# Four heads' scores as four 32-row tiles, a separate operand for the shift rows, and eight units of probabilities

## The chip, the cores and the metric

The kernel runs on one core of one Trainium2 chip. The metric is device time in microseconds of one execution. A time is a median over runs, and a profile is one execution with its trace.

## The reference, cut to what matters

Two layers work on x of shape (8, 512, 128). Layer 0 is causal attention with one head of 128, a residual and a layer norm, then an int8-quantised linear layer, again with residual and layer norm. Layer 1 is attention with 16 heads of 8 channels (each of its four linear layers has a low-rank addition that is merged into the weight ahead of time), residual and layer norm, then a mixture of experts with one expert of eight per token, residual and layer norm. The change is in the attention of layer 1:

```python
q = _split_heads(_lora_linear(x, Wq, Aq, Bq), b, n)
k = _split_heads(_lora_linear(x, Wk, Ak, Bk), b, n)
v = _split_heads(_lora_linear(x, Wv, Av, Bv), b, n)
attn = jnp.einsum('bhnd,bhmd->bhnm', q, k) * SCALE
attn = jax.nn.softmax(attn, axis=-1)
out = jnp.einsum('bhnm,bhmd->bhnd', attn, v)
```

## The kernel before, in words

Batches are the outer unit of work: `batches` runs a body for batch 0 and batch 1, then a loop of two passes with two bodies each (2 and 3, 4 and 5), then batches 6 and 7. Each engine has its own program, written in this order, and semaphores join them.

**One batch of layer 1's attention.** The 16 heads are four groups of four, and the 512 keys are four tiles of 128, so there are 16 steps, v = 0 to 15. A step has two units w = 2v and 2v + 1. A unit is two heads by 128 keys by 512 queries: two matmuls on TensorE into one of three PSUM buffers `unit`, then one exponential of 128 x 1024 on ScalarE (L1481) into one of four buffers of `probs`. `outputs` (L850) multiplies the four heads' probabilities of a step with the values, in four tiles of 32 columns (L861), eight passes. The exponential of unit w waits for the outputs of two steps earlier (L1480), as its buffer of `probs` must be free.

**The scores' operands.** Each head has 8 channels of float32, split into parts so that four products of parts give the score: 4 x 8 = 32 rows. Two more rows carry a shift of the scores per query. So a head takes 34 rows, and a pair of heads lies at partitions 0 and 64 (`TWIN`) of `stack_q` and `stack_k` and is computed by two matmuls side by side (L846). The shift is needed only if a bound on the scores is large. A flag `wide` per batch tells it. In `largest` (L811) TensorE waits for the flag and for the stack's loads, reads the flag (L815), and only if it is 1 computes the largest scores in a short loop (L816 on).

**TensorE's order in a batch.** `attend` (L836) issues for each v the scores of units 2v + 1 and 2v + 2, the outputs of step v - 1, and then `between` (L886), a piece of another batch's work: at v = 1 the next batch's tokens are turned, at v = 2 its keys are projected, at v = 3 its queries (`project`, L731), at later steps output projection, values, routing and so on. After step 15 comes `largest` of the next batch and that batch's first unit of scores.

**The load of the stack.** Projected keys and queries are split by VectorE, and SP's queue stores them to memory (L462, L464) and loads them back into the stack (`load_keys` L438, `load_queries` L446): eight transfers of 256 KB, each 16 rows of 16 KB, and two small ones of zeros (L457). For batch 0 the first groups of heads go ahead in eight transfers of 64 KB and the rest follows in eight of 192 KB, for which TensorE waits at w = 8 (L841).

Of the kernel before, what the change touches and what calls it, by code (L numbers as in the profile page):

```python
# [5 lines left out]
F32 = mybir.dt.float32  # L6
# [35 lines left out]
STACK = PAIRS * HD + PARTS  # L42
TWIN = 64
HEAD_PAIRS = HEADS // 2
HIGH = 0xFFFFF000
STACK_LOADS = 2 + 2 * 2 * PARTS
# [49 lines left out]
def build(nc, a, out):  # L96
    with ExitStack() as ctx:  # L97
# [28 lines left out]
        shift_one = sb("shift_one", [PARTS, SEQ])  # L126
        shift_zero = sb("shift_zero", [PARTS, SEQ])
# [28 lines left out]
        probs = sb("probs", [P, 4, 2, SEQ])  # L156
# [28 lines left out]
        stack_q = sb("stack_q", [TWIN + STACK, 2, HEAD_PAIRS, SEQ], F32R)  # L185
        stack_k = sb("stack_k", [TWIN + STACK, 2, HEAD_PAIRS, SEQ], F32R)
        stage_q = sb("stage_q", [TWIN + PAIRS * HD, SEQ], F32R)
        stage_k = sb("stage_k", [TWIN + PAIRS * HD, SEQ], F32R)
# [123 lines left out]
        N_CONST = 14  # L312
# [33 lines left out]
        shift_step, pair_staged = sem("shift_step"), sem("pair_staged")  # L346
# [34 lines left out]
        def _(sp):  # L381
# [30 lines left out]
            for par in range(2):  # L412
                for s in range(2):
                    sp.dma_start(stack_k[TWIN * s + PAIRS * HD:TWIN * s + STACK, par, :, :].bitcast(F32),
                                 shift_one[:].unsqueeze(1).to_broadcast([PARTS, HEAD_PAIRS, SEQ])) \
                        .then_inc(stack_ones_set, 16)
# [15 lines left out]
            def load_keys(par, first, n, loaded):  # L432

                for c in range(2):
                    for s in range(2):
                        at = TWIN * s + c * PARTS * HD
                        src = parts_dram[1][par].rearrange("i (d h) n -> (i d) h n", d=HD)
                        sp.dma_start(stack_k[at:at + PARTS * HD, par, first:first + n, :].bitcast(F32),  # L438
                                     src[:, s * HEAD_PAIRS + first:s * HEAD_PAIRS + first + n, :]).then_inc(loaded, 16)

            def load_queries(par, first, n, loaded):
                for c in range(2):
                    for s in range(2):
                        at = TWIN * s + c * PARTS * HD
                        src = parts_dram[0][par, c:c + PARTS].rearrange("i (d h) n -> (i d) h n", d=HD)
                        sp.dma_start(stack_q[at:at + PARTS * HD, par, first:first + n, :].bitcast(F32),  # L446
                                     src[:, s * HEAD_PAIRS + first:s * HEAD_PAIRS + first + n, :]).then_inc(loaded, 16)

            def stack_parts(b, par):
# [3 lines left out]
                here = HPG // 2 if is_first(b) else HEAD_PAIRS  # L453
                wait_apart(sp, pv_done, GROUPS * NT * (b - 1))

                for s in range(2):
                    sp.dma_start(stack_q[TWIN * s + PAIRS * HD:TWIN * s + STACK, par, :, :].bitcast(F32),  # L457
                                 shift_zero[:].unsqueeze(1).to_broadcast([PARTS, HEAD_PAIRS, SEQ])) \
                        .then_inc(stack_loaded[par], 16)
# [9 lines left out]
                if here < HEAD_PAIRS:  # L469
                    load_keys(par, here, HEAD_PAIRS - here, late_heads_loaded)  # L470
                    load_queries(par, here, HEAD_PAIRS - here, late_heads_loaded)

            def shift_rows(b, par):
# [3 lines left out]
                with sp.If(flag == 1):  # L477
                    wait_apart(sp, stack_loaded[par], STACK_LOADS * loads(b, par))
                    if is_first(b):
                        sp.wait_ge(late_heads_loaded, 16 * (STACK_LOADS - 2))  # L480
                    with sp.Fori(0, HEAD_PAIRS) as q:
                        wait_apart(sp, max1_taken, HEADS * NT * b + 2 * NT * q + NT)
                        for stage, stack in ((stage_q, stack_q), (stage_k, stack_k)):
                            for s in range(2):
                                half = slice(TWIN * s, TWIN * s + PAIRS * HD)
                                sp.dma_start(stage[half, :].bitcast(F32),
                                             stack[half, par, bass.ds(q, 1), :].rearrange("k q n -> k (q n)").bitcast(F32)) \
                                    .then_inc(pair_staged, 16)
# [3 lines left out]
                    for s in range(2):  # L492
                        dst = stack_q[TWIN * s + PAIRS * HD:TWIN * s + STACK, par, :, :].bitcast(F32)
                        for t in range(NT):
                            src = shift_dram[t].rearrange("(q s) i n -> s i q n", s=2)[s]
                            sp.dma_start(dst[:, :, t * P:(t + 1) * P], src).then_inc(shift_loaded, 16)
                with sp.Else():
                    sp.sem_inc(pair_staged, 64 * HEAD_PAIRS)
                    sp.sem_inc(shift_stored, 16)
                    sp.sem_inc(shift_loaded, 32 * NT)  # L500
# [52 lines left out]
        def _(pe):  # L553
# [257 lines left out]
            def largest(b, par):  # L811

                pe.wait_ge(wide_ready, b + 1)
                wait_apart(pe, stack_loaded[par], STACK_LOADS * loads(b, par))
                flag = pe.value_load(wide[0:1, par:par + 1], min_val=0, max_val=1)  # L815
                with pe.If(flag == 1):  # L816
                    wait_apart(pe, exp1_done, UNITS * b)
                    with pe.Fori(0, HEAD_PAIRS) as q:
                        wait_apart(pe, pair_staged, 64 * HEAD_PAIRS * b + 64 * q + 64)
                        for s in range(2):  # L820
                            half = slice(TWIN * s, TWIN * s + PAIRS * HD)
                            for t in range(NT):

                                wait_apart(pe, max1_taken, HEADS * NT * b + 2 * NT * q + NT * s + t + 1)
                                nc.tensor.matmul(unit[t // 2][:, t % 2, :], stage_q[half, t * P:(t + 1) * P], stage_k[half, :],
                                                 start=True, stop=True, tile_position=(TWIN * s, 0)).then_inc(max1_ready, 1)
                    pe.wait_ge(max1_taken, HEADS * NT * (b + 1) + NT)
                    nc.tensor.matmul(unit[0][0:NT * HEADS, 0, 0:P], shift[:], ident[:], start=True, stop=True) \
                        .then_inc(shiftT_ready, 1)
                    pe.wait_ge(shiftT_split, b + 1)  # L830
                    pe.wait_ge(shift_loaded, 32 * NT * (b + 1))
                with pe.Else():
                    pe.sem_inc(max1_ready, HEADS * NT)
                    pe.sem_inc(shiftT_ready, 1)

            def attend(b, par):  # L836

                def scores(b, par, w):
                    g, mt, half = w // (2 * NT), (w // 2) % NT, w % 2
                    if is_first(b) and w == 2 * NT:  # L840
                        pe.wait_ge(late_heads_loaded, 16 * (STACK_LOADS - 2))  # L841
                    wait(pe, exp1_done, UNITS * b + max(w - 2, w // 2 - 1))
                    q = g * (HPG // 2) + half
                    for i in range(2):
                        rows = slice(TWIN * i, TWIN * i + STACK)
                        last = nc.tensor.matmul(unit_of(par, w)[:, i, :], stack_k[rows, par, q, mt * P:(mt + 1) * P],  # L846
                                                stack_q[rows, par, q, :], start=True, stop=True, tile_position=(TWIN * i, 0))
                    last.then_inc(s1_ready, 1)

                def outputs(b, par, v):  # L850
                    g, mt = v // NT, v % NT
                    if v == 0:
                        pe.wait_ge(v1_copied, b + 1)
                    if is_first(b) and v == 0:
                        pe.wait_ge(ffn_scaled, 2)
                    half, start, stop = g // SHARE, mt == 0 and g % SHARE == 0, mt == NT - 1 and g % SHARE == SHARE - 1
                    if start:
                        wait(pe, oT_copied, HALVES * b + half)
                    pe.wait_ge(exp1_done, UNITS * b + 2 * v + 2)
                    for j in range(HPG):  # L860
                        last = nc.tensor.matmul(pv[QUAD * j:QUAD * (j + 1), :], v1[:, par, mt, g * HPG + j, :],  # L861
                                                probs[:, (2 * v + j // 2) % 4, j % 2, :],
                                                start=start, stop=stop, tile_position=(0, QUAD * j))
                    last.then_inc(pv_done, 1)

                last_step = GROUPS * NT - 1
                if is_first(b):
# [820 lines left out]
```

## Time and profile before

| | us |
|---|---|
| runs: median (lowest to highest) | 493.2 (489.3 to 495.91) |
| the profiled execution's own time | 491.63 |
| its span | 489.7 |
| TensorE busy in the span | 414.8 (85%) |
| ScalarE busy | 318.4 (65%) |
| VectorE busy | 252.1 (51%) |
| POOL busy | 141.1 (29%) |
| mean granted clock of TensorE | 0.92 |

The span is the stretch that the trace covers, and 1.93 us of the execution's time lie around it. PE is TensorE's matmul unit, PEld its weight loads, ACT is ScalarE, DVE is VectorE, POOL is GpSimd and SP is the engine that issues transfers. A busy share is a mean over all stages; layer 1's attention reaches from 117.88 us (the first scores) to 412.88 (the last exponential) and is read batch by batch.

### The profile page before, as it was taken

What the parts mean: (1) busy time and instruction counts of PE and PEld (TensorE: products, weight loads), DVE (VectorE), ACT (ScalarE), POOL (GpSimd) and SP (SyncE); (2) the same over time, 40 slices, a digit from 0 to 9 for tenths busy, and PEclk for the clock granted to TensorE, in tenths of its full rate; (3) what the DMA queues carried; (4) which work ended last, traced back from release to release, by engine and by line L of the source; (5) the groups of instructions that cost most, each with busy time, mean ns of one, the idle gap of its engine ahead of it and who ended that gap; (6) DMA issues with size and microseconds to landing.
All of it is one profiled execution on the core that took longest, in us unless ns stands there. A gap on an engine that the chain in (4) does not pass through costs nothing. (4 is left out here: it accounts for less than half of the span.)

```text
span 489.7 us, 9075 instructions
## 1 busy us (share of the span) xinstructions
PE 414.8 (85%) x2798; PEld 205.4 (42%) x2798; DVE 252.1 (51%) x909; ACT 318.4 (65%) x433; POOL 141.1 (29%) x193
## 2 busy tenths in 40 slices
PE   5997998154898999999999999999999998408970
PEld 4786786121232244344243343244243333307960
DVE  0475776647334266466466466466465163421460
ACT  2674573003698689889889889889889996013310
POOL 7011111223002022422422522522422333430685
PEclk9999999565999799999999999999999999558995
DMA  7591000019593195295296296296196000015840
GB/s 210 121 304 36 27 0 1 1 58 179 115 168 46 50 183 75 94 181 80 93 172 88 74 171 86 76 171 86 64 171 90 9 1 25 2 36 124 223 127 29
DMA packets 36332, 47.15 MB, mean 96 GB/s; under 512 B 6512, under 2 KB 26876, under 8 KB 35272
## 3 DMA queue, kind: packets, MB, share of 16 engines
q1 hardware_dynamic: 34248, 43.64, 45.5%
q0 software_dynamic: 2048, 3.07, 1.9%
q8 instruction: 18, 0.29, 0.3%
q14 instruction: 18, 0.15, 0.2%
HBM read 28.26 MB, written 20.02 MB: 99 GB/s over the span
## 5 line engine op out<-in xcount | busy, mean ns | idle before, releaser
L1481 ACT ACTIVATE probs<-unit 128x1024 f32<-128x1024 f32 x256 | 250.4, 1030 | 50.9 <-PE unit L846 32.1
L861 PE MATMUL pv<-probs,v 128*32 128x512 f32 x1024 | 138.9, 615 | 1.3 <-ACT probs L1481 0.5
L846 PE MATMUL unit<-stack_q,stack_k 34*128 34x512 f32 x512 | 100.3, 460 | 7.6 <-issue 4.7
L846 PEld LDWEIGHTS unit<-stack_q,stack_k 34*128 34x128 f32 x512 | 41.1, 188 | 63.6 <-ACT probs L1481 39.9
L1612 POOL DMA_INDIRECT dispatch<-rows,slot x32 | 32.3, 1010 | 31.9 <-DVE slot L1280 20.1
L861 PEld LDWEIGHTS pv<-probs,v 128*32 128x32 f32 x1024 | 20.3, 108 | 46.3 <-issue 27.9
L1596 POOL TENSOR_TENSOR rstd_t<-eps_t,half_power 128x4 f32<-128x4 f32 x8 | 8.5, 1057 | 100.0 <-DVE eps_b L1201 100.0
L287 POOL TENSOR_SCALAR norm_f_eps<-norm_f_moments 128x4 f32<-128x4 f32 x8 | 1.8, 230 | 89.8 <-DVE norm_f_moments L281 89.8
L999 DVE TENSOR_REDUCE neg_max<-unit 128x1 f32<-128x128 f32 (+3 forms) x32 | 15.6, 488 | 20.7 <-PE unit L596 20.2
L1114 DVE TENSOR_SCALAR parts_k<-misc 128x512 uint32<-128x512 uint32 x8 | 5.5, 692 | 39.1 <-PE misc L731 39.1
L617 PE MATMUL unit<-probs,p0T 128*128 128x128 f32 x160 | 23.9, 280 | 0.1
L1404 ACT ACTIVATE probs<-unit,neg_max 128x128 f32<-128x128 f32 (+3 forms) x32 | 16.9, 529 | 9.5 <-DVE neg_max L999 9.3
L595 PE MATMUL unit<-probs 128*128 128x128 f32 (+3 forms) x64 | 22.5, 435 | 0.0
L1514 ACT ACTIVATE oT<-misc 128x256 f32<-128x256 f32 x8 | 3.1, 384 | 27.9 <-PE misc L947 27.9
L1410 ACT ACTIVATE p0T<-unit 128x128 f32<-128x128 f32 (+3 forms) x32 | 13.9, 434 | 11.2 <-PE unit L604 11.2
L617 PEld LDWEIGHTS unit<-probs,p0T 128*128 128x128 f32 x160 | 20.4, 191 | 1.5 <-ACT p0T L1410 1.1
L287 POOL TENSOR_SCALAR norm_a_eps<-norm_a_moments 128x4 f32<-128x4 f32 x8 | 1.8, 231 | 66.1 <-DVE norm_a_moments L281 66.1
L1195 DVE TENSOR_TENSOR xbo<-misc,xbo 128x512 f32<-128x512 f32 x8 | 5.5, 692 | 27.1 <-PE misc L776 27.1
L731 PE MATMUL misc<-x2T,w1T 128*128 128x512 f32 x30 | 17.7, 673 | 0.9 <-ACT x2T L1463 0.7
L1463 ACT ACTIVATE x2T<-misc 128x512 f32<-128x512 f32 x8 | 4.7, 593 | 20.1 <-PE misc L724 20.1
L1656 POOL DMA_INDIRECT out_x<-oT,slot_id x16 | 16.3, 1017 | 4.7 <-issue 4.4
L955 PE MATMUL unit<-oT,wi 128*128 128x256 f32 x64 | 16.7, 409 | 0.9 <-ACT oT L1514 0.9
(195 smaller groups left out, 647.6 us busy)
## 6 DMA issues: line engine op xcount, KB each, us to landing
stack_k<-parts_dram_k SPq DMA_DIRECT2D x28, 256.0 KB
stack_q<-parts_dram_q SPq DMA_DIRECT2D x28, 256.0 KB
parts_dram_k<-parts_k SPq DMA_DIRECT2D x8, 512.0 KB, 2.8
parts_dram_q<-parts_q SPq DMA_DIRECT2D x8, 512.0 KB, 2.8
dispatch<-empty_row SPq DMA_DIRECT2D x1, 2080.0 KB, 12.5
oT<-in_L_attn_x SPq DMA_DIRECT2D x8, 256.0 KB, 4.3
wi<-in_L_ffn_wi SPq DMA_DIRECT2D x8, 256.0 KB, 3.4
wo<-in_L_ffn_wo SPq DMA_DIRECT2D x8, 256.0 KB, 3.5
```

Of the source, the lines that this page charges most:

```text
L595: nc.tensor.matmul(b_s[:, t % 2, 0:n], qT0[:, par, t * P:n], xT[:, par, 0:n], start=True, stop=False)
L617: last = nc.tensor.matmul(dst, p0T[:, t % 2, m * P:(m + 1) * P], v0[:, par, m * P:(m + 1) * P], start=(m == 0), stop=(m == t))
L731: nc.tensor.matmul(misc[:] if n else work(b, 1), w1T[:, n, :], x2T[:], start=True, stop=True).then_inc(qk_ready[n], 1)
L846: last = nc.tensor.matmul(unit_of(par, w)[:, i, :], stack_k[rows, par, q, mt * P:(mt + 1) * P], stack_q[rows, par, q, :], start=True, stop ...
L861: last = nc.tensor.matmul(pv[QUAD * j:QUAD * (j + 1), :], v1[:, par, mt, g * HPG + j, :], probs[:, (2 * v + j // 2) % 4, j % 2, :], start= ...
L955: last = nc.tensor.matmul(unit[par][:, c // 2, (c % 2) * CAP:(c % 2 + 1) * CAP], wi[:, par, c * P:(c + 1) * P], slotT[:, par, :], start=Tr ...
L999: nc.vector.tensor_reduce(neg_max[:, par, t:t + 1], b_s[:, t % 2, 0:(t + 1) * P], AX.X, ALU.max, negate=True).then_inc(max0_ready, 1)
L1404: nc.scalar.activation(p0[:, t % 2, 0:n], b_s[:, t % 2, 0:n], ACT.Exp, bias=neg_max[:, par, t:t + 1], accum_out=row_sum[:, par, t:t + 1]). ...
L1410: nc.scalar.activation(p0T[:, t % 2, 0:(t + 1) * P], b_pT[:, t % 2, 0:(t + 1) * P], ACT.Copy).then_inc(p0T_copied, 1)
L1481: nc.scalar.activation(probs[:, w % 4, :, :], unit_of(par, w)[:], ACT.Exp).then_inc(exp1_done, 1)
L1612: nc.gpsimd.indirect_dma_start(dispatch, bass.IndirectOffsetOnAxis(ap=slot[:, t:t + 1].bitcast(U32), axis=0), rows[:, t, :], None, bounds_ ...
L1656: nc.gpsimd.indirect_dma_start(out_rows, bass.IndirectOffsetOnAxis(ap=slot_id[:, par, s:s + 1].bitcast(U32), axis=0), final[:, par, s, :], ...
```

## The change

- A group's four heads lie in one stack, at partitions 0, 32, 64 and 96, each with exactly 32 rows: `stack_q` and `stack_k` are [128, 2, 4, 512]. A step's scores are four matmuls, both units at once, after one wait.
- The shift rows get operands of their own, `shift_q` and `shift_k`, and are added by four more matmuls that are issued only in the wide path.
- `attend` reads the flag first. Its two branches each hold the whole batch: `largest` and the steps with shift, or the steps without. The first scores of a batch come behind the branch.
- `probs` has eight buffers (`DEPTH`), and the exponential of unit w waits for the outputs of four steps earlier.
- The stack is loaded in 16 transfers of 128 KB (for batch 0 in 16 of 32 KB and 16 of 96 KB), the zeros are not loaded any more, and the ones go into `shift_k` in four small transfers. The permuted copy of the weights puts the channels in the order (channel, head of group, group).

```diff
-HEAD_PAIRS = HEADS // 2
-STACK_LOADS = 2 + 2 * 2 * PARTS
+STACK_LOADS = 2 * 2 * HPG
+DEPTH = 8
...
-        probs = sb("probs", [P, 4, 2, SEQ])
+        probs = sb("probs", [P, DEPTH, 2, SEQ])
...
-                for c in range(2):
-                    for s in range(2):
-                        at = TWIN * s + c * PARTS * HD
-                        src = parts_dram[1][par].rearrange("i (d h) n -> (i d) h n", d=HD)
+                src = parts_dram[1][par].rearrange("i (d h) n -> (i d) h n", d=HD)
+                for j in range(HPG):
+                    for c in range(2):
+                        at = QUAD * j + c * PARTS * HD
                         sp.dma_start(stack_k[at:at + PARTS * HD, par, first:first + n, :].bitcast(F32),
-                                     src[:, s * HEAD_PAIRS + first:s * HEAD_PAIRS + first + n, :]).then_inc(loaded, 16)
+                                     src[:, j * GROUPS + first:j * GROUPS + first + n, :]).then_inc(loaded, 16)
...
-                here = HPG // 2 if is_first(b) else HEAD_PAIRS
+                here = 1 if is_first(b) else GROUPS
...
+            def scores(b, par, u, shifted):
+
+                g, mt = u // NT, u % NT
+                if is_first(b) and u == NT:
+                    pe.wait_ge(late_heads_loaded, 16 * STACK_LOADS)
+                wait(pe, exp1_done, UNITS * b + 2 * u - 1)
+                for j in range(HPG):
+                    rows = slice(QUAD * j, QUAD * (j + 1))
+                    dst = unit_of(par, 2 * u + j // 2)[:, j % 2, :]
+                    last = nc.tensor.matmul(dst, stack_k[rows, par, g, mt * P:(mt + 1) * P], stack_q[rows, par, g, :],
+                                            start=True, stop=not shifted, tile_position=(QUAD * j, 0))
+                    if not shifted and j % 2:
+                        last.then_inc(s1_ready, 1)
+                if shifted:
+                    for j in range(HPG):
+                        rows = slice(QUAD * j, QUAD * j + PARTS)
+                        dst = unit_of(par, 2 * u + j // 2)[:, j % 2, :]
+                        last = nc.tensor.matmul(dst, shift_k[rows, :], shift_q[rows, g, :],
+                                                start=False, stop=True, tile_position=(QUAD * j, 0))
+                        if j % 2:
+                            last.then_inc(s1_ready, 1)
...
+            def steps(b, par, shifted):
+                scores(b, par, 0, shifted)
+                for v in range(last_step + 1):
+                    if v < last_step:
+                        scores(b, par, v + 1, shifted)
                     if v:
                         outputs(b, par, v - 1)
                     elif not is_first(b):
                         outputs(b - 1, 1 - par, last_step)
                     between(b, par, v)
...
+            def attend(b, par):
+
+                wait_apart(pe, wide_ready, b + 1)
+                wait_apart(pe, stack_loaded[par], STACK_LOADS * loads(b, par))
+                flag = pe.value_load(wide[0:1, par:par + 1], min_val=0, max_val=1)
+                with pe.If(flag == 1):
+                    largest(b, par)
+                    steps(b, par, True)
+                with pe.Else():
+                    pe.sem_inc(max1_ready, HEADS * NT)
+                    pe.sem_inc(shiftT_ready, 1)
+                    steps(b, par, False)
                 if is_last(b):
                     outputs(b, par, last_step)
-                else:
-                    largest(b + 1, 1 - par)
-                    scores(b + 1, 1 - par, 0)
...
-                    wait(act, pv_done, GROUPS * NT * b + w // 2 - 1)
-                    nc.scalar.activation(probs[:, w % 4, :, :], unit_of(par, w)[:], ACT.Exp).then_inc(exp1_done, 1)
+                    wait(act, pv_done, GROUPS * NT * b + w // 2 - DEPTH // 2 + 1)
+                    nc.scalar.activation(probs[:, w % DEPTH, :, :], unit_of(par, w)[:], ACT.Exp).then_inc(exp1_done, 1)
```

## Rows read from the trace of the kernel before

**Rows 1.** Page, part 2: forty slices, busy tenths and granted clock.

```profile
PE   5997998154898999999999999999999998408970
...
PEclk9999999565999799999999999999999999558995
```

**Rows 2.** Windows, batches 3 and 7: stretch, length, busy us by engine.

```profile
232.43:269.38 36.95, 36.50 (x268) 13.99 (x265) 22.57 (x83) 32.78 (x37) 12.08 (x14) 1.00 0.65 117
379.52:412.88 33.36, 32.70 (x238) 11.83 (x238) 11.99 (x50) 31.59 (x36) 9.45 (x10) 1.00 0.04 12
```

**Rows 3.** Timeline of TensorE: start, busy us, line, operation, count.

```profile
231.00 0.50 PE L846 MATMUL unit<-stack_q,stack_k 34*128 34x512 f32 x2
231.43 1.06 PE L861 MATMUL pv<-probs,v 128*32 128x512 f32 x8
232.43 0.96 PE L846 MATMUL unit<-stack_q,stack_k 34*128 34x512 f32 x6
...
237.30 0.73 PE L846 MATMUL unit<-stack_q,stack_k 34*128 34x512 f32 x4
237.97 1.06 PE L861 MATMUL pv<-probs,v 128*32 128x512 f32 x8
...
241.78 1.10 PE L731 MATMUL misc<-x2T,w1T 128*128 128x512 f32 x2
```

**Rows 4.** Timeline of ScalarE: batch 3's start, and batch 7.

```profile
233.05 4.83 ACT L1481 ACTIVATE probs<-unit 128x1024 f32<-128x1024 f32 x5 [0.41 <-PE unit L846]
...
396.41 7.44 ACT L1481 ACTIVATE probs<-unit 128x1024 f32<-128x1024 f32 x8 [0.29 <-PE pv L861]
```

**Rows 5.** Page, part 5: exponentials, busy and idle time.

```profile
L1481 ACT ACTIVATE probs<-unit 128x1024 f32<-128x1024 f32 x256 | 250.4, 1030 | 50.9 <-PE unit L846 32.1
```

**Rows 6.** Timeline of SP's queue in batch 3.

```profile
244.45 0.37 SPq L462 DMA_DIRECT2D parts_dram_q<-parts_q  x1
...
245.45 2.34 SPq L438 DMA_DIRECT2D stack_k<-parts_dram_k  x4
248.51 1.70 SPq L446 DMA_DIRECT2D stack_q<-parts_dram_q  x4
```

**Rows 7.** Windows in batch 3; DMA share and GB/s stand last.

```profile
245.00:249.00 4.00, 4.00 (x30) 1.33 (x28) 2.06 (x8) 3.73 (x5) 0.00 (x0) 1.00 1.28 311
249.00:264.00 15.00, 15.00 (x115) 6.94 (x113) 10.62 (x42) 13.40 (x15) 5.46 (x6) 1.00 0.93 110
266.00:267.00 1.00, 1.00 (x12) 0.30 (x12) 0.97 (x2) 1.00 (x3) 0.00 (x0) 1.00 0.10 22
```

**Rows 8.** Timeline of TensorE, batch 0 to batch 1.

```profile
156.22 0.96 PE L846 MATMUL unit<-stack_q,stack_k 34*128 34x512 f32 x6 [1.72 <-issue]
...
168.06 1.11 PE L731 MATMUL misc<-x2T,w1T 128*128 128x512 f32 x2
```

**Rows 9.** Tile wide, 140 to 160 us.

```profile
L815 PEldq TENSOR_LOAD <-wide x1: 313/313/313, 155.0 to 155.0; - x1
```

**Rows 10.** DMA, 195.58 to 232.43: packets, MB, share of engines.

```profile
q8 instruction: 3, 0.05, 0.7%
```

**Rows 11.** DMA, 269.38 to 343.23: all its queues.

```profile
q1 hardware_dynamic: 3016, 7.47, 60.9%
q0 software_dynamic: 384, 0.66, 2.5%
```

**Rows 12.** Windows; the granted clock is third from the end.

```profile
124.50:154.00 29.50, 27.97 (x191) 8.97 (x190) 11.06 (x29) 25.22 (x28) 0.00 (x0) 1.00 0.75 127
158.40:165.20 6.80, 6.76 (x28) 1.91 (x26) 0.54 (x1) 4.71 (x6) 0.00 (x0) 0.50 0.06 12
```

**Rows 13.** Timeline of TensorE, wait for late heads.

```profile
128.99 0.50 PE L846 MATMUL unit<-stack_q,stack_k 34*128 34x512 f32 x2 [1.46 <-DMA stack_q<-parts_dram_q]
```

**Rows 14.** Timeline of SP's queue, first loads.

```profile
109.89 2.25 SPq L438 DMA_DIRECT2D stack_k<-parts_dram_k  x4
112.62 1.70 SPq L446 DMA_DIRECT2D stack_q<-parts_dram_q  x4
```

More of the change, by code:

```diff
@@ L811, in largest @@
             def largest(b, par):
[L813 to L859, printed above, removed]
-                    for j in range(HPG):
[L861 to L867, printed above, removed]
-                    largest(0, 0)
-                    scores(0, 0, 0)
-                for v in range(last_step):
-                    scores(b, par, 2 * v + 1)
-                    scores(b, par, 2 * v + 2)
@@ new lines, in largest @@
+                wait_apart(pe, exp1_done, UNITS * b)
+                with pe.Fori(0, GROUPS) as g:
+                    wait_apart(pe, quad_staged, 32 * GROUPS * b + 32 * g + 32)
+                    for j in range(HPG):
+                        head = slice(QUAD * j, QUAD * (j + 1))
+                        for t in range(NT):
+                            wait_apart(pe, max1_taken, HEADS * NT * b + HPG * NT * g + NT * j + t + 1)
+                            nc.tensor.matmul(unit[t // 2][:, t % 2, :], stage_q[head, t * P:(t + 1) * P], stage_k[head, :],
+                                             start=True, stop=True, tile_position=(QUAD * j, 0)).then_inc(max1_ready, 1)
@@ new lines, in outputs @@
+            def outputs(b, par, v):
+                g, mt = v // NT, v % NT
+                if v == 0:
+                    pe.wait_ge(v1_copied, b + 1)
+                if is_first(b) and v == 0:
+                    pe.wait_ge(ffn_scaled, 2)
+                half, start, stop = g // SHARE, mt == 0 and g % SHARE == 0, mt == NT - 1 and g % SHARE == SHARE - 1
+                if start:
+                    wait(pe, oT_copied, HALVES * b + half)
+                pe.wait_ge(exp1_done, UNITS * b + 2 * v + 2)
+                for j in range(HPG):
+                    last = nc.tensor.matmul(pv[QUAD * j:QUAD * (j + 1), :], v1[:, par, mt, g * HPG + j, :],
+                                            probs[:, (2 * v + j // 2) % DEPTH, j % 2, :],
+                                            start=start, stop=stop, tile_position=(0, QUAD * j))
+                last.then_inc(pv_done, 1)
@@ L877, in attend @@
                     between(b, par, v)
-                scores(b, par, UNITS - 1)
-                outputs(b, par, last_step - 1)
+            def attend(b, par):
[9 more added lines that the diff above has]
+                    steps(b, par, False)
                 if is_last(b):
                     outputs(b, par, last_step)
-                else:
-                    largest(b + 1, 1 - par)
-                    scores(b + 1, 1 - par, 0)
             def between(b, par, v):
```

79 lines of the change are left out of this document (37 added, 42 removed).

## The prediction, made blind

> **What bounds the kernel now.** I read the slices of the page first, then one batch of layer 1 in a window, then TensorE's own order in it, and last the queue that loads the next batch. The reader is to see in [rows 1] that from the eleventh slice to the thirty-third (layer 1's attention, 118 to 413 us) TensorE is at eight or nine tenths, its clock at 9 but for the fourteenth slice, where it is 7. [rows 2] says it with numbers: of the 36.95 us of batch 3 TensorE works 36.50, so TensorE's own order of work is the limit of a steady batch. ScalarE is busy 32.8 us of it.
>
> From [rows 3]: two units of scores (four tiles of 64 rows, in pairs) take 0.67 us (237.30 to 237.97), one unit alone 0.43 (231.00 to 231.43), the outputs of a step 1.00 (231.43 to 232.43). Sixteen steps of 0.67 + 1.00 are 26.7 us, and the work of other batches between the steps is the rest, 36.5 - 26.7 = 9.8, call it 10. Batch 3 starts with its first scores at 232.43 (they stand in the row of that time) and projects the next batch's queries at 241.78, so 9.35 us later.
>
> What is ScalarE's floor? [rows 4]: eight exponentials in 7.44 us give (7.44 - 1.02)/7 = 0.92 apart, and the first of a batch starts 0.62 us after its first scores (233.05 - 232.43). So 32 take 29.4 us, with three copies and a small exponential some 31. ScalarE waits 50.9 us in all ahead of its exponentials, 32.1 of it for scores [rows 5]: it follows TensorE and does not lead it.
>
> Behind TensorE lies a second chain, which is nearly as long: the queries of the next batch are projected, split, stored to memory and loaded back into the stack. [rows 6] shows its issues after 241.78: stores at 244.45, loads of keys from 245.45, loads of queries from 248.51. [rows 7] shows the transfers fill the DMA engines to 0.93 at 110 GB/s and are gone by about 266 (a share of 0.10 in the next us). That is 266.0 - 241.78 = 24.2 us after the projection began. The next batch starts at 269.38, the end of the window in [rows 2], so 3.4 us are spare. At the end of batch 0 nothing is: TensorE stands still for 1.72 us ahead of 156.22, where batch 1 starts [rows 8], and in that gap the flag of the wide path is read at 155.0 [rows 9], 1.2 us before the first matmul. With the 0.1 us since the last transfer that is the turn: 1.3 us.
>
> **The change part by part.**
>
> Scores of four heads at once. Each step issues four tiles of 32 rows, where it issued two pairs of 64-row tiles. No row shows four row tiles side by side. From below the cost is one unit alone, 0.43 (that unit already is two tiles side by side over the same 512 queries, so not less); from above today's 0.67. Four column tiles do run side by side in the outputs (eight passes in 1.00 us), so I take 0.43. Sixteen steps save 16 x 0.24 = 3.8 us: TensorE's own sum falls to 16 x 1.43 + 10 = 32.9, and 1.3 us of waiting at the start of a batch (the second step's scores wait for the first exponential, which ends at 0.62 + 1.03 and is passed on at 1.75; TensorE has been done since 0.43) makes it 34.2.
>
> Eight units of probabilities. ScalarE no longer waits for outputs two steps back, but TensorE or the loads are late next and ScalarE's 31 us lie below both. I count nothing (the waits in [rows 4], 0.3 to 0.4 us each, are hidden by ScalarE's own spare 4 us; at most this spare is lost).
>
> First scores behind the branch. Today the first scores of the next batch end the attention of this one, and a step then does two more units ahead. After the change a batch starts with one step's scores, and the next wait for its exponentials. Up to the projection of the queries, in the fourth step, the fifth scores then wait for the seventh exponential. The first ends at 1.65; the next six come in pairs at 1.95 a pair (0.92 and 1.03), with 0.1 a pair until the scores are handed over and one copy of 0.5 among them, so the seventh ends at 1.65 + 3 x 2.05 + 0.5 = 8.3. Scores 0.43 and outputs 1.00 follow, and the projection starts at 9.8, not 9.35 (below: 9.35, if nothing of this waits; above: 10.5, if each hand-over costs 0.3 as the waits in [rows 4] do).
>
> The loads. The same bytes in twice as many transfers of half the length, sixteen rows each as before. By [rows 7] the engines are full at this form of 16 rows, so I keep 24.2 us. From below: the new stack uses all 128 partitions, and if that let the transfers run at the 311 GB/s that the stretch with the stores reaches (245 to 249 in [rows 7]), the 15.0 us at 110 GB/s would be 15.0 x 110/311 = 5.3, so -9.7. From above: eight more issues, at 1.70/4 to 2.34/4 us each [rows 6], say 0.45, none of them hidden: +3.6. I take nothing because the row of the same form (16 rows, full engines) is the nearest.
>
> The branch. Both ways now hold a whole batch's instructions, and the narrow way jumps over the wide one: some 270 matmuls with their weights and waits, and 100 more. In the loop's first pass three blocks of instructions came per batch, at 0.7% of 16 engines over 36.85 us, so 0.007 x 16 x 36.85 / 3 = 1.4 us each [rows 10]; in the second pass of the loop, from 269.38 on, none: only the queues of data have a row [rows 11]. Today's branch goes over a loop of a few instructions. The jump costs between nothing (the target is held) and two blocks and their start, 3.5; I take one block, 1.4, on the path, because nothing on TensorE can be issued until it lands. By that row alone the sum has 1.4. The Trainium skill's "Runtime: NRT & Kernel Launch", in "Instruction fetch mechanics", says that a taken branch to code outside the fetched window makes the engine wait for a fetch. No row of before shows such a jump; the answer without a fetch in the second pass [rows 11] agrees that held code is not fetched again. By the page a jump is free or one fetch, which is the range above, and its first side is the second rival.
>
> The clock. After the 1.72 us gap the granted clock is 0.50 from 158.4 to 165.2 [rows 12], that is 1.2 and not 2.4 GHz, and the queries are projected at 168.06, 11.84 us after the start and not 9.35: 2.5 us lost [rows 8]. But the gap of 1.46 us in [rows 13] was followed by a full clock [rows 12]. So a gap like the first costs 0 or 2.5 us.
>
> The sum of a batch: queries projected at 9.8, loads 24.2, turn 1.3, jump 1.4: 36.7 from start to start. TensorE is done at 34.2, so it stands still for 2.5 us, longer than the gap that lost the clock; I count its 2.5: 39.2 us. Six batches (b1 to b6) take 235.2 after 379.52 - 156.22 = 223.3 now [rows 2, 8]: +11.9.
>
> The start: today's first scores wait for eight loads at 0.45 us each [rows 14]; sixteen small ones make that 8 x 0.45 = 3.6 later, less 0.4 because the loads of queries waited that long for their store (109.89 + 2.25 to 112.62): +3.2. The first jump +1.4, the second batch's +1.4, and the wait for the late heads (1.46 in [rows 13]) is then met: -1.4. Together +4.6. The last batch is at 33.4 us, 1.6 above ScalarE's 31.6 plus its wait for the first scores [rows 2]; it can win these 1.6, and a slow clock at its start takes them: 0. The constants, the four smaller transfers of ones and the permuted copy of the weights (POOL, SP and ScalarE long before layer 1) lie beside other work: 0, and at most their few tenths if that cover goes. The wide path's added matmuls are not run: the 8 flags of this input take the other way (no row shows a matmul of the wide path).
>
> 491.6 + 11.9 + 4.6 = 508.1 us. This stands against the profiled execution's 491.63; the median of the runs is 493.2, 1.6 more, and inside their spread, so I add nothing. About 2% (10 us) is what a measurement of this kernel tells from no change.
>
> **The rivals.**
>
> Only one of the two prices falls due. The first: jump paid, clock held: 36.7 x 6 = 220.2, -3.1, with +4.6 and -1.6 for the last batch: 491.5. Or the jump is free and the clock lost: 35.3 + 2.5 = 37.8, 37.8 x 6 = 226.8, +3.5, start +1.8: 497. For it speaks [rows 13], against it that the gap is over 1.72 us. Same, chance 0.27.
>
> The other side: the jump target is held and the gap is short. A batch is 35.3: 35.3 x 6 = 211.8, -11.5, start +1.8, last batch -1.6: 480.3. If the loads are shorter too, TensorE's 34.2 binds: 6 x 34.2 = 205.2, -18.1, and 473.7. It decides at a gap under 1.5 us. For it speaks [rows 11], where a held loop fetches nothing; against it, that the loop holds twice the code after the change and that the first passes of [rows 10] do fetch. Faster, chance 0.23.
>
> The change does not do what it says: the tiles of 32 rows do not run side by side, scores stay at 0.67. Then the queries are projected 5 x 0.24 = 1.2 us later, 40.4 x 6: 515; and if the issues add 3.6 us to every load, 42.8 x 6 = 256.8: 530. Slower, chance 0.10.
>
> **How the numbers follow.** The forecast has 0.40; its own range, 498 to 518, is from a clock loss of half the size to a jump of 3. The others have 0.27, 0.23 and 0.10. The range reaches down to the case of loads that are shorter too, and up past the tiles that do not run together; the load that adds 3.6 us is left out: 474 to 522. Faster is the second rival's 0.23. Within 2%: 0.27 and 0.05 of the forecast, 0.32. Slower: 0.35 and 0.10, 0.45.
>
> **What would show it.** Right: score groups of 0.43 for a step in TensorE's order; a gap of 2 to 3 us at each batch's start, a block of instructions fetched in it, and a clock of half after it; loads that end 24 us after the projection. The forecast is wrong if the loop's second pass fetches nothing, if the gap is under 1.5 us, if the loads take under 20 us, or if four tiles take over 0.5.

## The result, and the profile after

The changed kernel takes 524.38 us (median of 4 runs, 521.29 to 526.87) against 492.8 for the kernel before (the median of the four runs for which the table ahead has 493.2): a ratio of 1.064 (95% interval 1.055 to 1.073). The direction was forecast, the size was not: 508 was predicted, and 522 was the top of the range.

The profiled execution took 524.5 us, its span 522.6. Its slices (part 2 of the page), to be held against [rows 1]:

```profile
PE   6999993314995996996995799699699699427980
...
PEclk9999996575997997998999799799799789956995
```

TensorE now drops to 5 to 7 tenths once in every batch, and its clock drops with it, seven times. Before, both strings were nearly flat in layer 1. Batches 2, 3 and 7 in windows (stretch, length, busy us of the engines, granted clock third from the end) answer to [rows 2]:

```profile
202.22:243.46 41.24, 35.71 (x264) 12.67 (x264) 22.50 (x82) 31.96 (x36) 12.13 (x14) 0.92 0.53 104
243.46:288.60 45.14, 35.57 (x264) 12.54 (x265) 22.49 (x82) 31.97 (x36) 15.28 (x18) 0.88 0.49 102
410.70:445.62 34.92, 32.30 (x238) 10.20 (x238) 11.65 (x49) 31.13 (x35) 7.90 (x9) 0.85 0.04 11
```

TensorE is busy for less than before (35.71 against 36.50) and the batch is 4.3 us longer: 5.5 us of it TensorE stands still. Its order of work at the seam of two batches, and in the middle of one (start, busy us, line, operation, count, idle time before):

```profile
197.51 1.06 PE L852 MATMUL pv<-probs,v 128*32 128x512 f32 x8
202.22 0.51 PE L828 MATMUL unit<-stack_q,stack_k 32*128 32x512 f32 x4 [3.64 <-issue]
203.91 0.80 PE L828 MATMUL unit<-stack_q,stack_k 32*128 32x512 f32 x4 [1.19 <-ACT probs L1480]
...
214.43 1.10 PE L721 MATMUL misc<-x2T,w1T 128*128 128x512 f32 x2
...
226.83 0.51 PE L828 MATMUL unit<-stack_q,stack_k 32*128 32x512 f32 x4
227.27 1.07 PE L852 MATMUL pv<-probs,v 128*32 128x512 f32 x8
```

Four tiles of 32 rows take 0.44 us (226.83 to 227.27), against 0.67 for two units in [rows 3]: that part does what it says. But ahead of the batch's first scores TensorE idles 3.64 us for "issue", that is for nothing that the profile has as a wait, and 1.19 more for the first exponential. When was the flag read in this gap? The rows of tile wide, for two seams:

```profile
L874 PEldq TENSOR_LOAD <-wide x1: 307/307/307, 197.8 to 197.8; - x1
...
L874 PEldq TENSOR_LOAD <-wide x1: 307/307/307, 239.0 to 239.0; - x1
```

The flag is read at 197.8, while the last outputs still run, and the first scores come at 202.22, 4.4 us later; the next seam is the same (239.0 to 243.46, 4.5). Before, 1.2 us lay between them [rows 8, 9]. What moves in between is instructions alone (DMA in 198.14 to 202.22 us: packets, MB, share of 16 engines; and, behind the dots, all of q8 on the page):

```profile
q8 instruction: 1, 0.02, 1.4%
q14 instruction: 1, 0.01, 0.5%
...
q8 instruction: 37, 0.61, 0.5%
```

The blocks of q8 are TensorE's code: this page has 37 of them, that of before 18, and that of a run below in which TensorE's program alone differs from this one 47. One block comes in the gap. It starts between 199.4 and 200.5 us and is on its way for 0.9 us (5.3% of 16 engines in these 1.1 us). No packet of any queue starts in the 1.6 us from the reading of the flag to 199.4, and none in the 1.7 us from 200.5 to the first scores. The next block starts behind these, between 202.22 and 203:

```profile
q8 instruction: 1, 0.02, 5.3%
...
q8 instruction: 1, 0.02, 10.8%
```

Behind the gap the clock stands at 0.50, as it did once before [rows 12], and the loads of the stack are gone by 236 (the DMA share is 0.10 in the next us), 3 us ahead of the reading of the flag:

```profile
203.10:209.90 6.80, 5.83 (x27) 1.56 (x28) 0.69 (x1) 4.63 (x5) 3.75 (x4) 0.50 0.19 65
236.00:237.00 1.00, 1.00 (x12) 0.23 (x4) 0.30 (x2) 1.00 (x3) 0.00 (x0) 1.00 0.10 30
```

Where the 32.9 us of span went (522.6 - 489.7) is read by the first scores of each batch in the two traces. Batches 1 to 6 take 249.7 us against 223.3 (+26.4), the last +1.6, batch 0 +0.3. Layer 1 begins 4.6 us later: TensorE idles 10.44 us ahead of its first scores instead of 2.94, and the work ahead of that was done 2.9 us earlier in this execution. Behind layer 1 there is no difference (77.0 and 76.8 us).

### The profile page after: what moved, and what is told of

The parts are those of the page before. It is cut to its first block and busy times, and to the rows that moved or that the text cites. A ratio compares the mean times of both kernels' runs of the same rounds, so it can differ in the third digit from the quotient of the medians.

```text
span 522.6 us, 9123 instructions
## 1 busy us (share of the span) xinstructions
PE 401.4 (77%) x2798; PEld 192.2 (37%) x2798; DVE 251.5 (48%) x909; ACT 313.3 (60%) x433; POOL 140.0 (27%) x192
## 5 line engine op out<-in xcount | busy, mean ns | idle before, releaser
L1480 ACT ACTIVATE probs<-unit 128x1024 f32<-128x1024 f32 x256 | 243.0, 1042 | 72.0 <-PE unit L828 71.8
L852 PE MATMUL pv<-probs,v 128*32 128x512 f32 x1024 | 149.4, 659 | 1.1 <-DVE oT L1170 0.7
L828 PE MATMUL unit<-stack_q,stack_k 32*128 32x512 f32 x512 | 71.5, 548 | 54.9 <-issue 39.5
L828 PEld LDWEIGHTS unit<-stack_q,stack_k 32*128 32x128 f32 x512 | 26.9, 199 | 117.9 <-ACT probs L1480 62.1
L852 PEld LDWEIGHTS pv<-probs,v 128*32 128x32 f32 x1024 | 21.1, 112 | 35.7 <-issue 28.7
L1170 DVE COPY oT<-pv 128x512 f32<-128x512 f32 x16 | 11.1, 692 | 44.9 <-PE pv L852 44.8
L1513 ACT ACTIVATE oT<-misc 128x256 f32<-128x256 f32 x8 | 3.1, 384 | 29.1 <-PE misc L946 29.1
```

Of the source, the lines that this page charges most:

```text
L828: last = nc.tensor.matmul(dst, stack_k[rows, par, g, mt * P:(mt + 1) * P], stack_q[rows, par, g, :], start=True, stop=not shifted, tile_po ...
L1480: nc.scalar.activation(probs[:, w % DEPTH, :, :], unit_of(par, w)[:], ACT.Exp).then_inc(exp1_done, 1)
```

## The experiments

Three theories stood at the start. A: the jump over the wide way's code costs about 3 us at each seam, and the gap costs the clock as well. B: the jump is minor; the move of the first scores behind the reading of the flag makes the gap. C: the new tiles and loads are slower.

**A short branch.** The kernel after, with the steps once and behind the branch:

```diff
                 with pe.If(flag == 1):
                     largest(b, par)
-                    steps(b, par, True)
                 with pe.Else():
                     pe.sem_inc(max1_ready, HEADS * NT)
                     pe.sem_inc(shiftT_ready, 1)
-                    steps(b, par, False)
+                steps(b, par, False)
```

> The kernel after the change, but the branch on the flag holds only the search for the largest scores; the steps stand once, behind it, without the shift rows (left out: the four shift matmuls of a step in the wide path, which this input never takes). Theory A (the far jump costs about 3.0 us at each batch's start, 4.4 from the reading of the flag to the first scores against 1.4 before, and its gap takes the clock): the gap ahead of each batch's first scores falls to 1 us or less, no stretch of half clock after it, batches of 34 to 36 us, and some 482 us in all. Theory B (it is the move of the first scores behind the reading of the flag, with one step issued ahead, that stops TensorE and takes the clock): the jump's 3 us go but the clock still falls at each start, batches of 38, and about 500. Theory C (tiles of 32 rows and 16 transfers are what costs): no change from 524.

Measured: 487.04 us, a ratio of 0.986 to the kernel before (0.977 to 0.995). The windows of two batches, and TensorE's waits in 130 to 410 us:

```profile
232.27:268.59 36.32, 33.24 (x264) 12.14 (x264) 22.91 (x86) 31.76 (x36) 12.52 (x14) 1.00 0.60 118
305.44:341.16 35.72, 33.23 (x263) 12.16 (x264) 22.52 (x83) 31.76 (x36) 12.11 (x14) 1.00 0.61 112
```

```profile
PE unit L828 <- ACT probs L1479: 13.2, 23, 1.2
PE unit L828 <- issue: 3.7, 6, 1.6
```

The same wait for issue in the changed kernel, from 130 us on (total, times, longest):

```profile
PE unit L828 <- issue: 29.1, 7, 7.5
```

So the branch with all its code is worth 524.4 - 487.0 = 37 us, more than the whole loss; the rest of the change together gains 1.4% (0.5 to 2.3%). C falls. B is right in part: the clock still fell at three of seven seams, those where the gap for issue was 1.55, 0.84 and 0.55 us and the wait for the first exponential followed it; at the others, with 0.33 us or less, it held. The batches of these three seams took 37.99, 37.33 and 36.85 us, and the full ones with a held clock 34.98 to 36.32, which is most of the 5 us by which 482 was missed. These two windows give another number: at full clock TensorE's own sum is 33.2 us, so the 35.7 of the changed kernel hold 2.5 us of slow clock.

**The branch alone, on the kernel before.** Its flag is read at the start of the batch, and each way holds all the steps; tiles, loads and four buffers stay:

```diff
...
+                flag = pe.value_load(wide[0:1, par:par + 1], min_val=0, max_val=1)
+                with pe.If(flag == 1):
+                    largest(b, par)
+                    steps()
+                with pe.Else():
+                    pe.sem_inc(max1_ready, HEADS * NT)
+                    pe.sem_inc(shiftT_ready, 1)
+                    steps()
...
-                    largest(b + 1, 1 - par)
-                    scores(b + 1, 1 - par, 0)
```

> The kernel before with one part of the change alone: the branch on the flag stands at the start of the batch and each of its ways holds all steps of the batch; tiles, loads and buffers as before. Theory A: 4.4 us from the reading of the flag to the first scores, a gap of 3 to 4 us and half a clock at each start, batches of 42 to 44 us and 525 to 535 in all, so slower than the changed kernel, which has the cheaper scores. Theory C: within 2% of 493.

Measured: 545.51 us, 1.109 (1.097 to 1.120), somewhat over the range that theory A gave. A window of batch 2 and TensorE's waits in 130 to 470 us:

```profile
215.18:258.20 43.02, 39.75 (x265) 15.02 (x265) 22.57 (x82) 33.12 (x36) 11.75 (x14) 0.90 0.55 100
```

```profile
PE unit L839 <- issue: 42.2, 8, 13.5
```

This shows the price on a kernel that has nothing else of the change. The longest wait, 13.5 us, stands ahead of batch 0's first scores, while the late heads are being loaded. The flag is read at 119.48, and until 128 us the trace has packets of the data's queue only, which fill the engines; the block of instructions starts behind them, ahead of the first scores at 131.78 (DMA in 119.48 to 128 and in 128 to 131.78):

```profile
q1 hardware_dynamic: 183, 1.13, 108.4%
...
q8 instruction: 1, 0.02, 2.8%
```

That the fetch queues behind these loads fits, but was not tried by itself.

**Four shorter branches per batch**, each with four steps in either way:

```diff
...
+                for first in range(0, GROUPS * NT, 4):
+                    vs = list(range(first, first + 4))
+                    with pe.If(flag == 1):
+                        if first == 0:
+                            largest(b, par)
+                        steps(b, par, True, vs)
+                    with pe.Else():
...
+                        steps(b, par, False, vs)
```

> The kernel after the change with the same code in both ways, but cut in four branches per batch, each over four steps. If the price is one of distance (code that is not held has to be fetched), the jumps are a quarter as long and land in code that is already on its way: some 490 us. If every jump over code costs the same 3 us and TensorE's queue hides 1 of it, four per batch cost 8 us a batch more than none, and the clock falls each time: 550 or more.

Measured: 525.23 us, 1.066 (1.056 to 1.076). Neither expectation. TensorE's timeline shows no gap for issue over 1.2 us at most of these branches, but two inside batches, in the middle of a step's scores (5.7 us, shown here, and 6.0), one of 3.5 at a seam, and one of 10.6 at the end of batch 3, where the loop goes back:

```profile
258.06 0.49 PE L828 MATMUL unit<-stack_q,stack_k 32*128 32x512 f32 x2
264.27 0.79 PE L828 MATMUL unit<-stack_q,stack_k 32*128 32x512 f32 x2 [5.72 <-issue]
```

A quarter of the distance is thus mostly free, but the code is as long as before, and fetches of it hit elsewhere (47 blocks in the page's queue table): TensorE's waits for issue come to 29.9 us, as much as the 29.1 of the changed kernel, and these four gaps are 25.8 of them. It is not the length of one jump alone that counts. Nor is it the number of blocks: the next run has 35.

**A branch around each step's scores alone**, so that only eight matmuls stand in one way and four in the other, and the wide path is whole:

```diff
+                def either(u):
+                    with pe.If(flag == 1):
+                        scores(b, par, u, True)
+                    with pe.Else():
+                        scores(b, par, u, False)
...
```

> The kernel after the change with the branch around the scores of each step alone (eight matmuls in one way, four in the other), the rest of the step standing once: 17 short branches per batch, and all of the wide path kept. Theory A with short jumps free: as the first run of this set, 482 to 490 us. If each branch costs TensorE's queue the 0.9 us that lie between the flag and the first scores today and this is not hidden: 16 x 0.9 = 14 us per batch, some 600 us.

Measured: 494.78 us, 1.004 (0.999 to 1.009). The seventeen branches of a batch are nearly hidden (0.9 us each would have given 600). The span is 6.6 us above the short branch's (492.3 and 485.7), and 4.5 of it are batch 3 alone, at whose end the loop goes back: 40.83 us against 36.32 there. The gap ahead of batch 4's first scores, here and with the short branch:

```profile
271.04 0.80 PE L828 MATMUL unit<-stack_q,stack_k 32*128 32x512 f32 x4 [4.20 <-issue]
...
268.59 0.50 PE L828 MATMUL unit<-stack_q,stack_k 32*128 32x512 f32 x4 [0.84 <-issue]
```

So most of the difference is not the branches themselves, but the way back of a loop that has become longer.

**Less distance.** The short branch, with eight steps of filling in the way not taken. That is 128 matmuls to jump over (eight steps of 8 + 8), against some 328 in the changed kernel (sixteen steps, and the 264 - 192 = 72 of other batches' work), so two fifths rather than half:

```diff
                 with pe.If(flag == 1):
                     largest(b, par)
+                    for u in range(8):
+                        scores(b, par, u, True)
+                        outputs(b, par, u)
```

> The run with the short branch, and in the way that is not taken eight steps of scores and outputs as a filling, so that the jump passes about half as much code as in the changed kernel (the filling is not executed; the shift matmuls of the steps are left out as there). If a jump out of the held code has one price however far it goes: 4.3 us again from the flag to the first scores, half a clock after it, batches of 40 to 41, 515 to 522 us. If the price goes with the distance: 2.9 us, batches of 38, about 500. If half the distance still lands in held code: 487.

Measured: 517.17 us, 1.051 (1.042 to 1.061). From the flag to the first scores of batches 1 to 7 it takes 4.7, 2.1, 4.9, 3.4, 5.0, 2.1 and 4.3 us in this trace, each the first scores' start less the flag's. So the price isn't in proportion to the distance: at four of the seven seams it is that of the changed kernel (4.3 to 5.0), where the loop goes back it is 3.4, and at two seams 2.1. The trace shows what these two have in common. A block had started ahead of the reading of the flag, and none starts from there to the first scores; at the seam of batch 3 (4.9 us) the block starts behind the reading. Blocks in 196 to 197.2 us, ahead of batch 2 (flag at 197.27; none in 197.2 to 199.39, the first scores), in 360 to 361, ahead of batch 6 (flag at 361.02; none in 361 to 363.1), and in 234.9 to 239.9, ahead of batch 3 (flag at 234.99):

```profile
q8 instruction: 1, 0.02, 6.0%
...
q8 instruction: 1, 0.02, 7.8%
...
q8 instruction: 1, 0.02, 1.8%
```

As far as these seams show, a fetch that is on its way when the jump comes is mostly paid already. Code that is never executed costs 30 us here (517.2 - 487.0).

**The ways exchanged.** The way without shift stands first and falls through; at its end it jumps over the other.

```diff
-                with pe.If(flag == 1):
-                    largest(b, par)
-                    steps(b, par, True)
-                with pe.Else():
+                with pe.If(flag == 0):
                     pe.sem_inc(max1_ready, HEADS * NT)
                     pe.sem_inc(shiftT_ready, 1)
                     steps(b, par, False)
+                with pe.Else():
+                    largest(b, par)
+                    steps(b, par, True)
```

> The kernel after the change with its two ways exchanged: the way without shift falls through, and jumps over the other way's code at its end. Theory A (distance and size of the code): the same price in another place, 515 to 530 us. Rival (what costs is the taken branch right ahead of the first scores, and code that follows in line is free): the 3 us go at each start, 490 to 500.

Measured: 528.76 us, 1.075 (1.066 to 1.084). The flag is read 1.0 to 1.3 us ahead of the scores now, as before the change, and the gap at the seams is still there, 3.5 to 4.4 us (8.9 where the loop goes back). The jump over the code costs about the same at the end of a batch as at its start.

**The loop written out.** TensorE's program of layer 1 for eight batches in a row:

```diff
-            batches(pe, layer1)
+            for each in range(BATCH):
+                layer1(each, each % 2)
```

> The kernel after the change with TensorE's program of layer 1 written out for eight batches in place of the loop (the other engines keep theirs). Batch 3 of the changed kernel, the one at whose end the loop goes back, took 45.1 us against 41.2 of its neighbours. If that is the fetch of the loop's code after the jump back: 41.2 there too, and 520 us in all. If it is something else of that batch (its loads): 45 again and 524.

Measured: 520.32 us, 1.055 (1.045 to 1.064). Batch 3, from 243.94 on, is like its neighbours:

```profile
243.94:284.79 40.85, 35.73 (x265) 12.76 (x265) 22.45 (x82) 31.97 (x36) 11.83 (x13) 0.92 0.54 105
```

So the 45.14 us of batch 3 in the changed kernel hold the jump back to the loop's start, which costs some 4 us more than its seams otherwise take.

**Four buffers of probabilities** in place of eight, on the short branch (`DEPTH = 4`).

> The run with the short branch, with four buffers of probabilities in place of eight (shift matmuls left out as there). As predicted, the eight buffers are worth nothing where TensorE binds: 487 within 1%. Rival: ScalarE's waits for outputs come back into the chain, 2 us per batch, 500 and more.

Measured: 567.26 us (550.87 to 572.76); the trace is of the longest of the four runs. The lines that group all of ScalarE's exponentials and TensorE's scores:

```profile
L1479 ACT ACTIVATE probs<-unit 128x1024 f32<-128x1024 f32 x256 | 251.3, 1022 | 129.9 <-PE pv L852 108.0 <-PE unit L828 21.9
...
L828 PE MATMUL unit<-stack_q,stack_k 32*128 32x512 f32 x512 | 74.3, 570 | 78.8 <-ACT probs L1479 70.0 <-issue 6.3
```

Even the shortest run is 64 us above the short branch with eight. The two engines now take turns: ScalarE waits 108 us for outputs, TensorE 70 us for exponentials. Both the expectation and the reason behind it fall, and the rival has the right wait, but at 2 us a batch where 64 us are 8.

**The batches joined.** On the short branch: the flag is read three steps ahead, and the seam is put in another order. The new loop over the steps:

```diff
...
+                for v in range(last_step + 1):
+                    if v == 0 and not is_first(b):
+                        outputs(b - 1, 1 - par, last_step)
+                    if v < last_step:
+                        either(b, par, v + 1, own)
+                    if v:
+                        outputs(b, par, v - 1)
+                    if v == 13 and not is_last(b):
+                        flag = read(b + 1, 1 - par)
+                    if v == last_step and not is_last(b):
+                        ready(b + 1, 1 - par, flag)
+                    between(b, par, v)
...
```

(`ready` holds the wait for the loads, the short branch and the first scores; `either` is the scores, without shift.)

> The short branch of the run with it (the shift matmuls of the wide path left out again), and the batches joined: the flag is read three steps ahead, the next batch's first scores are issued in the last step behind its outputs, and the last outputs of a batch go ahead of the next batch's second scores. Theory A with the clock lost to the gaps at a batch's start (0.5 to 1.5 us, then 1.1 to 1.2 for the first exponential): no gap over 0.8 us at a start, full clock through layer 1, batches of 33 to 34.5 us (TensorE's own 32.9), some 470 to 475 us. If the clock falls for another reason, or the loads bind: batches of 36 and 485 again.

Measured: 483.70 us, 0.980 (0.973 to 0.987). The gap at the seam is gone, but not the wait behind it: the third scores wait 1.32 us for an exponential in batches 2 to 7 (1.33 in batch 1). Batches 3 and 4 in windows:

```profile
227.54:262.82 35.28, 33.06 (x267) 12.12 (x263) 22.47 (x83) 31.76 (x36) 12.06 (x13) 1.00 0.62 121
262.82:299.74 36.92, 34.56 (x268) 12.57 (x264) 22.48 (x83) 31.76 (x36) 12.05 (x13) 0.95 0.59 108
```

The 33 to 34.5 us that I expected, and with them 470 to 475, left this wait out; and after one and the same wait the clock held in the first of these batches and fell in the second.

**Joined, with the branch around each step's scores**, `either` as above: all of the wide path is kept.

> The same joining of batches with a branch around each step's scores, so all of the wide path is kept. The step's branches cost 6.6 us of span in all between the two runs that differ by them: 476 to 482 us. If they hid only in the gaps that the joining removes, each would show its 0.2 to 0.3 us now: 16 x 0.3 x 8 = 38 us more, over 505.

Measured: 487.50 us, 0.985 (0.977 to 0.994). That is above the 476 to 482 expected, but far under 505: its steady batches are as short as without the branches, and the batch behind the loop's jump back is 8.7 us longer:

```profile
228.16:263.52 35.36, 33.14 (x268) 12.14 (x265) 22.27 (x81) 31.77 (x36) 11.89 (x13) 1.00 0.62 121
263.52:307.55 44.03, 36.25 (x266) 12.96 (x263) 22.43 (x82) 32.03 (x36) 12.03 (x13) 0.88 0.49 92
```

**The same, written out** for eight batches on TensorE, by the edit shown above.

> The joined batches with a branch around each step's scores (all of the wide path kept), TensorE's program of layer 1 written out as above. Its batch with the jump back took 44.0 us against 35.3 to 35.7 of the steady ones: without it some 479 us, under both kernels. If the longer straight code costs as much in fetches: 487 again.

Measured: 480.69 us, 0.974 (0.964 to 0.984): the version under both kernels, with the new tiles, the eight buffers and both paths. Its batch 4 answers to 44.03 above:

```profile
262.54:297.84 35.30, 33.26 (x267) 12.25 (x263) 22.48 (x83) 31.77 (x36) 12.05 (x13) 1.00 0.61 115
```

## Why the prediction missed

The jump, the gap at each batch's start and the half clock behind it came as forecast. The step that made the miss is the size of the jump, put at 1.4 us and measured at 3.1 more than a short branch's turn. A second step failed without showing in the number: the loads were to hold up each batch's start, and they didn't. Point by point:

- **The scores** were put at 0.43 us a step and took 0.44. TensorE's sum was put at 32.9 and is 33.2 at full clock.
- **The projection of the queries** was put at 9.8 and 2.5 of slow clock after the batch's start; it came at 214.43 - 202.22 = 12.2.
- **The loads** were put at 24.2 us from there and took some 22 (gone by 236). They ended 33.8 us after the start, and the flag was read at 36.8, when TensorE's order came to it. So the loads didn't gate a steady batch; TensorE's own order did. That the time of the reading (36.5 by the forecast) comes out nearly the same is luck: by the forecast's own numbers TensorE is done at 34.2 + 2.5 = 36.7 once its clock is slow, so that two paths were of one length. The forecast had added the slow clock to the loads' path alone.
- **The clock** was put at 2.5 us and costs 35.7 - 33.2 = 2.5.
- **The turn and the jump** were put at 1.3 + 1.4 = 2.7 and took 4.4 to 4.5. That is the step that failed. I took the time that one block's packet is on its way for the price of the jump. In the trace of after the jump costs 3.1 us more than the short branch's turn (4.4 less 1.3). One block comes in the gap, as forecast, but its packet isn't the price: 1.6 us go by ahead of it and 1.7 behind it. What happens in these two stretches the trace doesn't show. Six times 1.7 is 10 us of the 14.5 by which batches 1 to 6 exceed the forecast (249.7 - 235.2). The upper end that I had given for the jump, 3.5, holds the measured 3.1, though it was made of two blocks; with it the sum's eight jumps would have given 508.1 + 8 x 2.1 = 524.9.
- **The loop's jump back** was nowhere in the sum; it costs 4 us once, shown by the run that is written out, and is the rest of the 14.5. I had used the absence of fetches in the second pass [rows 11] for a rival, but not asked what twice the code does to it. In the second pass of after (DMA in 288.6 to 370.72 us) blocks do come:

```profile
q8 instruction: 8, 0.13, 0.6%
```

- **The start of layer 1**: the sixteen small loads were put at +3.2, and in the short branch's trace the wait is 6.16 us against 2.94, +3.2. The first jump, at 1.4, took the rest of 10.44, so 4.3. That the start and batch 0 together come to 4.6 + 0.3 us, where the forecast had 4.6, is luck: the jump cost 2.9 more, and the work ahead of layer 1 happened to end 2.9 earlier.
- **The last batch** was put at no change and lost 1.6, as its start has the slow clock too (0.53 in 410.7 to 421 us). With the short branch, where the clock held, it takes 32.33 us: 1.0 of the 1.6 was won, and the slow clock took 2.6.
- **The eight buffers** were counted at nothing. The reason was wrong, and so was the price without that cover ("at most this spare is lost", 4 us a batch): four buffers cost the short branch at least 64 us, 8 a batch. With scores of both units issued at once, the deeper buffers carry the new order; they aren't a spare. What eight would do for the kernel before was not run.

Of the rivals, the free jump was put at 480 us, and the short branch, which is nearly that case, took 487. The third, tiles that don't run side by side, had 515 and 530 us on either side of the result, but not its cause: a step's scores took 0.44.

The Trainium skill's "Runtime: NRT & Kernel Launch", section "Instruction fetch mechanics", states that a taken branch out of what has been fetched stalls the engine until the target arrives. The trace agrees: one block comes in the gap shown, and the waits for issue come to 29.1 us, which are 3.7 with the short branch.

## What to carry to other kernels

Code that is never executed can be a cost: if a rare path and a common path differ in a few instructions, put the branch around these and not around a whole stage, as each far jump cost some 3 us here, and the slow clock behind the gap another 2.5. Price a jump from the reading of its condition to the first instruction behind it, and ask what the longer code does to a loop's way back. When tiles become cheaper and are issued in larger groups, count the buffers that the groups need before calling deeper buffers a spare.

## What the runs showed of the hardware that was not expected

A jump forward over two fifths of a batch's code for TensorE took as long as one over all of it (4.3 to 5.0 us from the flag to the first scores at four of seven seams), and 2.1 us at the two seams where a block had started ahead of the flag. One block's packet is a minor part of it: in the gap shown, nothing moved for 1.6 us ahead of the block and for 1.7 us behind it. A wait of 1.32 us was followed by half a clock at one seam and by a full one at the next of the same run, and shorter ones (0.55 and 1.19 us, one after the other) by half a clock too, while 1.46 us held in [rows 13]: the clock of one seam can't be read from its longest gap alone. And seventeen branches per batch over a few instructions each are almost hidden behind TensorE's work: the trace is 6.6 us longer than the short branch's, and 4.5 of these are the loop's way back.
